# A fourth PSUM bank for the transposed scores of the last pair of heads

## The chip, the cores and the metric

The kernel runs on one core of a Trainium2 chip. The metric is the device time of one execution in microseconds (us). Three executions of the kernel before took 1078.05, 1078.21 and 1082.35 us, so the median is 1078.21 us.

The engines are named as in the profile: PE is the matrix engine TensorE, PEld its weight loads, DVE is VectorE, ACT is ScalarE, POOL is GpSimd and SP the engine that issues the DMAs. PSUM, the memory into which PE writes, has eight banks here of 128 partitions by 512 float32.

## The reference, cut to what matters

One transformer layer on x of shape (2, 1024, 512): causal attention with 32 heads of 16 columns, with rotary positions, then a layer norm, a gated feed-forward of inner width 1792, and another layer norm.

```python
scores = jnp.einsum('bqhd,bkhd->bhqk', xq, xk) * scale
scores = jnp.where(causal[None, None], scores, NEG_INF)
probs = jax.nn.softmax(scores.astype(jnp.float32), axis=-1)
out = jnp.einsum('bhqk,bkhd->bqhd', probs, xv).reshape(B, T, C)
x = _layernorm(x + out @ wo.T)
nx = x * jax.lax.rsqrt(var + RMS_EPS) * ln_w
x = _layernorm(x + (silu(nx @ gate_w.T) * (nx @ up_w.T)) @ down_w.T)
```

## The kernel before, in words

Each engine has a program of its own, and the programs meet only at semaphores. There are three stages. The first projects q, k and v, rotates q and k, and stores them. The second goes through 32 pairs of heads (16 pairs for each of the two batch rows; `STEPS` is 32). The third projects the attention's output, normalises it and runs the feed-forward in four blocks of 512 tokens (`NBLK` is 4). Float32 products are made of three matmuls of split parts (`product`, L1298).

**A pair of heads.** The scores are computed transposed, with keys on the partitions. For one head the causal triangle is cut into nine units of 512 columns (`ST_UNITS`, L82), called S0 to S8 below; the pair has 18, numbered n = 2 x unit + head. PE computes a unit for a head into a PSUM bank (`st_scores_of`, L1365): one matmul (L1376), or two where the unit joins two pieces (S6, S7, S8), and two small matmuls that add the causal mask (L1388) where the unit crosses the diagonal. ACT then takes the exponential of the whole bank into `probs` (`exps`, L848, the ACTIVATE of L855). Exponential n reads bank `st_ps[n % ST_RING]`; the ring has three banks, 4 to 6 (`ST_RING` is 3). So PE may write scores n only when exponential n - 3 is done, and that is the wait on `exp_done` in L1373.

**The values.** PE multiplies `probs` with the values (`values`, L1393, matmuls of L1413) in eight groups for each pair (`PV_GROUPS`, L104), called V0 to V7 below. Groups V0 to V3 of a pair run at the end of its own step, V4 to V7 in the next step. All accumulate in bank 7. When V7 is done, ACT copies bank 7 to `o_sb` (`output`, L858), which it does after its eighth exponential of the next pair (`COPY_AT`), and PE starts V0 of the next pair only after that copy (`o_copied`, L1402).

**The order on PE.** `step(t)` (L1419) runs through the string `ORDER`: "x" is one of the 18 scores, "p" one of the eight value groups. In steps 2 to 31 each "x" also computes scores of pair t for its row maxima (L1360, banks 0 to 3), which DVE reduces. Steps 32 and 33 have no maxima; there the two heads of a unit are computed together, at the even "x", with one wait for the later of both. Step 32 holds the scores of the 31st pair and, between them, the first output projection (`first_projection`, `project(0, s)`): four token tiles of 128 tokens, tile s into bank s (`c_ps(0, s)`). DVE adds each tile to the residual (L1142) and counts it in `sum1_done`. Step 33 holds the scores of the last pair alone, in this order with values of the pair before (V4 to V7) and of the last pair itself (V0 to V3):

S0, V4, S1, S2, V5, S3, V6, V7, S4, S5, V0, V1, S6, V2, S7, S8, V3.

After step 33 PE alternates the last pair's V4 to V7 with four groups of transposes of the normalised tokens (`turn`, L1511 and L1519), into banks 0 to 3. ACT and DVE turn those into `nx_hi` and `nx_lo` (L899, L1163), and `gate_up(0, 0, 0)` begins the feed-forward.

**ACT's program.** `for_steps(act, step)` (L146, L880) runs ACT's 32 pairs: the first four written out, the other 28 as a hardware loop of seven turns with four pairs each, where the pair's number is a register. `for_steps` is used by ACT alone.

Of the kernel before, what the change touches and what calls it, by code (L numbers as in the profile page):

```python
# [21 lines left out]
ACT = mybir.ActivationFunctionType  # L22
AX = mybir.AxisListType

P = 128
# [12 lines left out]
SCALE = float(HD) ** -0.5  # L38
# [9 lines left out]
STEPS = PAIRS_BATCH * BATCH  # L48
SLOTS = 4
# [44 lines left out]
UNITS = 2 * HEAD_UNITS  # L94
ST_RING, P_RING = 3, UNITS
# [25 lines left out]
def group_of(unit):  # L121
    return [g for g, units in enumerate(PV_GROUPS) if unit in units][0]
# [12 lines left out]
def at_columns(unit, part):  # L135

    return sum(n for _, _, n in unit[part + 1:]) * P


def at_least(engine, sem, value):  # L140

    if not isinstance(value, int) or value > 0:
        engine.wait_ge(sem, value)


def for_steps(engine, body):  # L146

    for t in range(SLOTS):
        body(t, t)
    with engine.Fori(1, STEPS // SLOTS) as i:  # L150
        for j in range(SLOTS):
            body(i * SLOTS + j, j)


class Place:
# [14 lines left out]
def layer_kernel(nc, x, xT, wqT, wkT, wvT, woT, ln_w, gateT, upT, downT, cos, sin, out):  # L170
    ctx = ExitStack()
    with ctx:
        def sem(name):
            return ctx.enter_context(nc.semaphore(name))
# [80 lines left out]
        probs = b("probs", [P, P_RING, BLK])  # L255
# [49 lines left out]
        bank = [psum[:, n, :] for n in range(8)]  # L305
# [3 lines left out]
        lead_ps = psum[:, 6:8, :]  # L309
        st_ps = bank[4:4 + ST_RING]  # L310
        o_ps = bank[7]
        y_ps = bank[0:4]
        gate_ps, up_ps = bank[4], bank[5]

# [39 lines left out]
        exp_done = sem("exp_done")  # L354
# [20 lines left out]
        sum1_done = sem("sum1_done")  # L375
# [425 lines left out]
        def _(act):  # L801
# [46 lines left out]
            def exps(t, units):  # L848
                for n in units:
                    if isinstance(t, int) and t == 0 and n == ROT_UNIT:  # L850
                        act.wait_ge(rot_lo_done, 4 * NBLK)
                    act.wait_ge(st_scores, t * UNITS + n + 1)

                    at_least(act, pv_done, (t - 1) * PV_STEP + group_of(n // 2) + 1)
                    nc.scalar.activation(probs[:, n, :], st_ps[n % ST_RING], ACT.Exp, scale=SCALE)\  # L855
                        .then_inc(exp_done, 1)

            def output(t, j):  # L858
# [10 lines left out]
            def step(t, j):  # L869
                if isinstance(t, int) and t == 0:  # L870
                    exps(t, range(0, COPY_AT // 2))
                    rotated_hi(NBLK - 1, 3)
                    exps(t, range(COPY_AT // 2, COPY_AT))
                    v_out(NBLK - 1, ST - 1, o_ps)
                else:
                    exps(t, range(0, COPY_AT))
                    output(t, j)
                exps(t, range(COPY_AT, UNITS))

            for_steps(act, step)  # L880


# [414 lines left out]
        def _(pe):  # L1297
# [50 lines left out]
            def max_scores_beside(t, n, k):  # L1348

                s, h = t % SLOTS, 1 - n % 2  # L1350
                use = (t - LEAD_STEPS) * UNITS + n
                to = max_ps[use % MAX_BANKS]
                if k == 0 and use < MAX_BANKS:
                    pe.wait_ge(proj_free, 2 + 4 * NBLK - MAX_BANKS // 2 + use // 2 + 1)
                elif k == 0:
                    pe.wait_ge(max_taken, taken_by(t) + n + 1 - MAX_BANKS)
                rows = slice(h * HALF_P, h * HALF_P + DATA)
                (qb, c), at = MAX_BESIDE[n // 2][k], max_columns(n // 2, k)
                w = max_width(qb, c)
                mm = nc.tensor.matmul(to[:, at:at + w], q_st[s][rows, qb * P:(qb + 1) * P],  # L1360
                                      k_st[s][rows, c * BLK:c * BLK + w], start=True, stop=True)
                if at + w == BLK:
                    mm.then_inc(max_scores, 1)

            def st_scores_of(t, j, own, heads, maxima=False):  # L1365

                s, unit = j % SLOTS, ST_UNITS[own]
                for part, (kb, q0, blocks) in enumerate(unit):
                    at, cut, last = at_columns(unit, part), kb == q0, part == len(unit) - 1
                    to = {h: st_ps[(2 * own + h) % ST_RING][:, at:at + blocks * P] for h in heads}  # L1370
                    if part == 0:

                        at_least(pe, exp_done, t * UNITS + 2 * own + heads[-1] + 1 - ST_RING)  # L1373
                    for h in heads:
                        rows = slice(h * HALF_P, h * HALF_P + STACK)
                        mm = nc.tensor.matmul(to[h], k_st[s][rows, kb * P:(kb + 1) * P],  # L1376
                                              q_st[s][rows, q0 * P:(q0 + blocks) * P], start=True, stop=not cut)
                        if last and not cut:
                            mm.then_inc(st_scores, 1)
                    if maxima:  # L1380
                        for k in range(part, len(MAX_BESIDE[own]) if last else part + 1):
                            max_scores_beside(t + 2, 2 * own + heads[0], k)
                    if cut:
                        for half, (cols, of) in enumerate(((slice(0, HALF_P), slice(0, HALF_P)),
                                                           (slice(0, P), slice(HALF_P, HALF_P + P)))):
                            for h in heads:
                                rows = slice(h * HALF_P, (h + 1) * HALF_P)
                                mm = nc.tensor.matmul(to[h][:, cols], pick[rows, half, :], hide_q[rows, of],  # L1388
                                                      start=False, stop=half == 1)
                                if last and half == 1:  # L1390
                                    mm.then_inc(st_scores, 1)
# [27 lines left out]
            def step(t, maxima=True, between=None):  # L1419

                if maxima:
                    pe.wait_ge(stack_in[t % SLOTS], t // SLOTS * 64 + 64)
                before = t - 2
                pe.wait_ge(m_in[before % SLOTS], before // SLOTS * 128 + 128)
                n = group = 0
                for what in ORDER:
                    if what == "x":
                        own, h = divmod(n, 2)
                        if t == LEAD_STEPS and n == 0:
                            pe.wait_ge(v_free, 2 + NBLK * ST - 1)  # L1430
                        if t == LEAD_STEPS and n == 2:
                            pe.wait_ge(max_taken, taken_by(LEAD_STEPS))
                        if maxima:
                            st_scores_of(before, before, own, (h,), maxima=True)
                        elif h == 0:
                            st_scores_of(before, before, own, (0, 1))
                            if between:
                                between(own)
                        n += 1
                    else:  # L1440
                        if group >= PV_LATE:
                            values(before, before, group - PV_LATE)
                        elif before >= 1:
                            values(before - 1, before - 1, group + PV_STEP - PV_LATE)
                        else:
                            project_v(NBLK // 2 - 1, 1, ST - 1, (group,), o_ps)
                        group += 1
# [21 lines left out]
            for tb in range(NBLK - 2, NBLK):  # L1469
                n, j = tb // 2, tb % 2  # L1470
# [154 lines left out]
```

## Time and profile before

| | before |
|---|---|
| median of three executions | 1078.21 us |
| profiled execution | 1078.91 us |
| its span, first to last instruction | 1077.1 us |
| mean granted clock of TensorE | 0.996 |
| PE busy | 1050.7 us (98%) |
| DVE busy | 769.8 us (71%) |
| ACT busy | 504.7 us (47%) |

The profile comes from one execution, 0.70 us above the median; 1.8 us of it lie outside the span. Busy times of different engines overlap. PE's share is a mean over all stages; a wait of PE is best looked for in the timeline of the stretch in which it falls.

### The profile page before, as it was taken

How to read it: one execution, taken by the hardware profiler on the slowest of the kernel's cores; microseconds unless marked ns; L12 is line 12 of the kernel's file. 1: busy time of each engine (PE TensorE's matmuls, PEld its weight loads, DVE VectorE, ACT ScalarE, POOL GpSimd, SP SyncE). 2: the span in 40 equal slices, each digit the busy share in tenths (PEclk: the TensorE clock that was granted, in tenths of full speed). 3: DMA queues.
4: the chain of work that ended last, by engine and by line, in shares of the span. 5: the costliest groups of instructions: out<-in, count | busy, mean ns of one | idle time of the engine just before them, and what ended most of it. 6: DMA issues, size and time to landing. Idle time of an engine off the chain costs nothing.

```text
span 1077.1 us, 22705 instructions
## 1 busy us (share of the span) xinstructions
PE 1050.7 (98%) x8224; PEld 782.5 (73%) x8224; DVE 769.8 (71%) x1987; ACT 504.7 (47%) x917; POOL 131.0 (12%) x231
## 2 busy tenths in 40 slices
PE   6999999999999999999989999999999999999996
PEld 5787666666666666666648888878887888878885
DVE  5667779999999999999725556476554756554444
ACT  4131128888888888888564312323132231322220
POOL 2541321000000003013110010000100001000001
PEclk9999999999999999999999999999999999999999
DMA  6776576667644467455042000111001200001001
GB/s 239 248 256 183 163 201 150 150 157 178 150 83 82 91 159 153 88 121 130 12 157 79 19 1 1 59 59 40 1 12 48 88 10 1 1 1 40 0 0 39
DMA packets 60313, 98.23 MB, mean 91 GB/s; under 512 B 9536, under 2 KB 26432, under 8 KB 60224
## 3 DMA queue, kind: packets, MB, share of 16 engines
q1 hardware_dynamic: 60224, 97.02, 33.7%
q8 instruction: 59, 0.97, 0.4%
q14 instruction: 30, 0.25, 0.1%
HBM read 58.46 MB, written 38.01 MB: 90 GB/s over the span
## 4 chain that ended last, share of the span: by engine, by line
PE 93%; DVE 4%; ACT 1%; issue 1%; DMA 1%; SPq 0%; POOLq 0%; POOL 0%; DVEq 0%; ACTq 0%
PE psum L1301 57%; PE psum L1413 15%; PE psum L1376 11%; PE psum L1360 5%; PE psum L1388 3%; PE psum L1344 1%; ACT probs L855 1%; PE psum L1519 1%; DMA x_raw<-xT 1%; DVE res L1198 1%; DVE x_lo L962 0%; DVE psum L1010 0%; DVE stats L1126 0%; DVE res L1288 0%; DVE row_max L1012 0%
## 5 line engine op out<-in xcount | busy, mean ns | idle before, releaser
L855 ACT ACTIVATE probs<-psum 128x512 f32<-128x512 f32 x576 | 303.4, 598 | 68.9 <-PE psum L1388 33.1
L1010 DVE CUSTOM_DVE_ANT_0 psum<-psum,later 128x128 f32<-128x128 f32 (+3 forms) x512 | 234.2, 521 | 16.0 <-PE psum L1344 12.9
L1376 PE MATMUL psum<-q_st,k_st 50*128 50x512 f32 (+3 forms) x768 | 219.9, 387 | 4.8 <-ACT probs L855 4.0
L1360 PE MATMUL psum<-k_st,q_st 48*128 48x512 f32 (+1 forms) x720 | 201.1, 389 | 0.0
L1376 PEld LDWEIGHTS psum<-q_st,k_st 50*128 50x128 f32 x768 | 124.4, 186 | 79.3 <-ACT probs L855 74.1
L1413 PE MATMUL psum<-probs,v_pair 128*32 128x256 f32 (+1 forms) x2816 | 179.1, 349 | 0.3 <-DVE row_max L1012 0.3
L1181 DVE TENSOR_TENSOR hid<-psum,hid 128x512 f32<-128x512 f32 x56 | 38.7, 690 | 152.7 <-PE psum L1301 152.6
L1012 DVE TENSOR_REDUCE row_max<-psum 128x1 f32<-128x512 f32 x240 | 147.5, 674 | 0.0
L912 ACT ACTIVATE hid<-psum 128x512 f32<-128x512 f32 x56 | 33.5, 598 | 208.0 <-PE psum L1301 190.1
L1388 PE MATMUL psum<-hide_q,pick 64*128 64x64 bf16 (+1 forms) x1024 | 121.0, 209 | 0.0
L1360 PEld LDWEIGHTS psum<-k_st,q_st 48*128 48x128 f32 x720 | 110.4, 186 | 1.2 <-DVE row_max L1010 1.2
L1413 PEld LDWEIGHTS psum<-probs,v_pair 128*32 128x32 f32 x2816 | 75.7, 109 | 37.7 <-ACT probs L855 6.6
L1301 PE MATMUL psum<-nx_hi,u_hi 128*128 128x512 f32 x224 | 87.4, 390 | 1.5 <-DVE hid L1181 1.5
L1301 PE MATMUL psum<-nx_hi,g_hi 128*128 128x512 f32 x224 | 88.1, 393 | 0.0
L1301 PE MATMUL psum<-nx_hi,g_lo 128*128 128x512 f32 x224 | 87.8, 392 | 0.0
L1301 PE MATMUL psum<-nx_lo,g_hi 128*128 128x512 f32 x224 | 87.7, 391 | 0.0
L1301 PE MATMUL psum<-d_hi,h_hi 128*128 128x512 f32 x224 | 87.6, 391 | 0.0
L1301 PE MATMUL psum<-d_lo,h_hi 128*128 128x512 f32 x224 | 87.6, 391 | 0.0
L1301 PE MATMUL psum<-d_hi,h_lo 128*128 128x512 f32 x224 | 87.3, 390 | 0.0
L1301 PE MATMUL psum<-nx_hi,u_lo 128*128 128x512 f32 x224 | 87.2, 389 | 0.0
L1301 PE MATMUL psum<-nx_lo,u_hi 128*128 128x512 f32 x224 | 87.2, 389 | 0.0
L1388 PEld LDWEIGHTS psum<-hide_q,pick 64*128 64x128 bf16 x1024 | 54.4, 96 | 25.9 <-issue 11.8
(122 smaller groups left out, 1636.5 us busy)
## 6 DMA issues: line engine op xcount, KB each, us to landing
qk_parts<-rot_hi SPq DMA_DIRECT2D x32, 512.0 KB, 5.3
q_st<-qk_parts SPq DMA_DIRECT2D x64, 192.0 KB, 5.2
k_st<-qk_parts SPq DMA_DIRECT2D x64, 192.0 KB, 5.8
qk_parts<-rot_lo SPq DMA_DIRECT2D x16, 512.0 KB, 6.0
attn_raw<-o_sb SPq DMA_DIRECT2D x64, 128.0 KB, 2.5
q_st<-m_turn SPq DMA_DIRECT2D x256, 2.0 KB
res<-x SPq DMA_DIRECT2D x4, 1024.0 KB, 6.0
recip<-sum_recip SPq DMA_DIRECT2D x16, 256.0 KB
```

The source lines that it names most:

```text
L855: nc.scalar.activation(probs[:, n, :], st_ps[n % ST_RING], ACT.Exp, scale=SCALE)\
L912: nc.scalar.activation(hid[:], gate_ps, ACT.Silu).then_inc(silu_done, 1)
L1010: return nc.vector.tensor_tensor_reduce(src, src, later[:, BLK - w:], 1.0, 2 * MASKED, ALU.add, ALU.max, to)
L1012: return nc.vector.tensor_reduce(to, src, AX.X, ALU.max)
L1181: nc.vector.tensor_tensor(hid[:], up_ps, hid[:], ALU.mult).then_inc(hid_done, 1)
L1198: nc.vector.tensor_tensor(z, y_ps[s], z, ALU.add).then_inc(sum2_done, 1)
L1301: mm = nc.tensor.matmul(to, left[a_], right[b_], start=first and n == 0, stop=last and n == len(PAIRS) - 1)
L1344: mm = nc.tensor.matmul(lead_ps[:, h, 0:w], q_st[t][rows, qb * P:(qb + 1) * P], k_st[t][rows, c * BLK:c * BLK + w], start=True, stop=True)
L1360: mm = nc.tensor.matmul(to[:, at:at + w], q_st[s][rows, qb * P:(qb + 1) * P], k_st[s][rows, c * BLK:c * BLK + w], start=True, stop=True)
L1376: mm = nc.tensor.matmul(to[h], k_st[s][rows, kb * P:(kb + 1) * P], q_st[s][rows, q0 * P:(q0 + blocks) * P], start=True, stop=not cut)
L1388: mm = nc.tensor.matmul(to[h][:, cols], pick[rows, half, :], hide_q[rows, of], start=False, stop=half == 1)
L1413: mm = nc.tensor.matmul(o_ps[rows:rows + 2 * HD, cols:cols + count * P].rearrange("r (q x) -> r q x", x=P), v_pair[j % 2][:, kb, h, :], we ...
```

## The change

The last pair's scores (t = 31) go round four banks, 4, 5, 6 and 2. Bank 2 held the third token tile of the first projection. Scores n of that pair go to the n % 4-th of them, and PE waits for exponential n - 4 instead of n - 3 where n is 4 or more. Ahead of S1, the first unit that writes bank 2 (n = 3), PE also waits until DVE has added the third tile (`sum1_done` at least 3). So that ACT's program can name another bank for the last pair, the last four pairs are written out after the loop, and the loop has six turns.

```diff
     for t in range(SLOTS):
         body(t, t)
-    with engine.Fori(1, STEPS // SLOTS) as i:
+    with engine.Fori(1, STEPS // SLOTS - 1) as i:
         for j in range(SLOTS):
             body(i * SLOTS + j, j)
+    for j in range(SLOTS):
+        body(STEPS - SLOTS + j, j)
...
+        LAST_BANK = 2
+        last_ps = [*st_ps, bank[LAST_BANK]]
+
+        def scores_bank(t, n):
+
+            return last_ps[n % len(last_ps)] if t == STEPS - 1 else st_ps[n % ST_RING]
+
+        def scores_before(t, n):
+
+            if t < STEPS - 1:
+                return t * UNITS + n + 1 - ST_RING
+            return t * UNITS + n + 1 - (len(last_ps) if n >= len(last_ps) else ST_RING)
...
-                    nc.scalar.activation(probs[:, n, :], st_ps[n % ST_RING], ACT.Exp, scale=SCALE)\
+                    nc.scalar.activation(probs[:, n, :], scores_bank(t, n) if isinstance(t, int) else st_ps[n % ST_RING],
+                                         ACT.Exp, scale=SCALE)\
                         .then_inc(exp_done, 1)
...
-                    to = {h: st_ps[(2 * own + h) % ST_RING][:, at:at + blocks * P] for h in heads}
+                    to = {h: scores_bank(t, 2 * own + h)[:, at:at + blocks * P] for h in heads}
                     if part == 0:

-                        at_least(pe, exp_done, t * UNITS + 2 * own + heads[-1] + 1 - ST_RING)
+                        at_least(pe, exp_done, scores_before(t, 2 * own + heads[-1]))
+                        if (t, own) == (STEPS - 1, 1):
+                            pe.wait_ge(sum1_done, LAST_BANK + 1)
```

## Rows read from the trace of the kernel before

**Rows 1.** The page's part 4: the chain that ended last, share by engine

```profile
PE 93%; DVE 4%; ACT 1%; issue 1%; DMA 1%; SPq 0%; POOLq 0%; POOL 0%; DVEq 0%; ACTq 0%
```

**Rows 2.** That chain in order of time: start us, length us, work

```profile
186.60 1.22 PE psum L1413 x26
...
198.77 1.22 PE psum L1413 x26
...
235.27 1.22 PE psum L1413 x26
...
567.59 98.31 PE psum L1301 x432
```

**Rows 3.** Busy us of engines in a stretch of the steady pairs; PEclk is granted clock

```profile
162.00:189.00 27.00, 27.00 (x360) 17.88 (x363) 26.48 (x90) 21.81 (x43) 3.77 (x10) 1.00 0.62 144
```

**Rows 4.** Timeline of PE, step 33: start us, length us; idle before and releaser

```profile
549.27 0.50 PE L1376 MATMUL psum<-q_st,k_st 50*128 50x512 f32 x2
550.53 0.50 PE L1376 MATMUL psum<-q_st,k_st 50*128 50x512 f32 x2 [0.76 <-ACT probs L855]
...
551.07 0.84 PE L1413 MATMUL psum<-probs,v_pair 128*32 128x128 f32 x12
551.90 0.50 PE L1376 MATMUL psum<-q_st,k_st 50*128 50x512 f32 x2
...
552.42 1.29 PE L1413 MATMUL psum<-probs,v_pair 128*32 128x128 f32 x28
553.65 0.50 PE L1376 MATMUL psum<-q_st,k_st 50*128 50x512 f32 x2
...
555.02 0.50 PE L1376 MATMUL psum<-q_st,k_st 50*128 50x512 f32 x2 [0.76 <-ACT probs L855]
...
555.54 1.07 PE L1413 MATMUL psum<-probs,v_pair 128*32 128x256 f32 x16
556.55 0.33 PE L1376 MATMUL psum<-q_st,k_st 50*128 50x128 f32 x2
...
557.14 0.64 PE L1413 MATMUL psum<-probs,v_pair 128*32 128x256 f32 x8
557.97 0.38 PE L1376 MATMUL psum<-q_st,k_st 50*128 50x256 f32 x2 [0.19 <-ACT probs L855]
...
559.39 0.44 PE L1376 MATMUL psum<-q_st,k_st 50*128 50x384 f32 x2 [0.76 <-ACT probs L855]
...
559.97 2.73 PE L1413 MATMUL psum<-probs,v_pair 128*32 128x256 f32 x24
562.63 1.06 PE L1519 MATMUL psum<-ident,attn 128*128 128x128 f32 x4
...
565.56 0.66 PE L1519 MATMUL psum<-ident,attn 128*128 128x128 f32 x4
```

**Rows 5.** Timeline of ACT in the same step

```profile
548.43 1.08 ACT L855 ACTIVATE probs<-psum 128x512 f32<-128x512 f32 x2 [0.34 <-PE psum L1388]
549.88 1.09 ACT L855 ACTIVATE probs<-psum 128x512 f32<-128x512 f32 x2 [0.37 <-PE psum L1376]
...
553.84 0.59 ACT L867 COPY o_sb<-psum 128x512 f32<-128x512 f32 x1
...
557.32 1.08 ACT L855 ACTIVATE probs<-psum 128x512 f32<-128x512 f32 x2 [0.58 <-PE psum L1376]
```

**Rows 6.** Timeline of DVE: the sum of the third token tile

```profile
537.21 0.69 DVE L1142 TENSOR_TENSOR res<-psum,res 128x512 f32<-128x512 f32 x1 [2.67 <-PE psum L1301]
```

**Rows 7.** PE alone in two stretches: length, busy us, matmuls, granted clock, DMA

```profile
547.00:551.00 4.00, 2.95 (x38) 1.00 1.05 397
...
560.00:563.50 3.50, 3.50 (x30) 0.51 0.00 0
```

**Rows 8.** The page's part 6: DMA issues, KB each, us to landing

```profile
attn_raw<-o_sb SPq DMA_DIRECT2D x64, 128.0 KB, 2.5
...
down_sb<-downT SPq DMA_DIRECT2D x1, 3584.0 KB, 13.5
```

## The prediction

> **What bounds the kernel now.** I read the chain of work that ended last first. PE holds 93% of it [rows 1], so only what lets PE go on sooner can move the end. The same chain in order of time shows where PE is not held up by anybody: from 567.59 us on it is one piece of 98.31 us of feed-forward matmuls [rows 2], and in the steady pairs PE is busy 27.00 of 27.00 us [rows 3]. Neither stage is touched by a bank of the last pair. So I looked at the only place that uses the new bank, step 33, in the timelines of PE and ACT. PE stands there four times, each time released by an exponential: 0.76 us ahead of S2 (550.53), 0.76 ahead of S5 (555.02), 0.19 ahead of S7 (557.97) and 0.76 ahead of S8 (559.39) [rows 4]. That is 2.47 us. The reason is the ring: a unit of two heads takes two of three banks, so PE may begin it only when the first exponential of the unit before is over, and the second exponential alone, some 0.5 us, must cover the new scores, which need 0.61 us from their first matmul to their exponential without a mask (549.27 to 549.88) and 0.77 with two pieces and a mask (556.55 to 557.32) [rows 4, 5]. Step and ACT wait for one another in turn.
>
> Right behind it a second loss shows: the granted clock is 0.51 in 560.00 to 563.50, the lower of its two levels (1.2 instead of 2.4 GHz) [rows 7], under V3 and V4 (24 matmuls from 559.97) and the first transposes (562.63) [rows 4].
>
> **The change part by part.** First the four waits. With four banks unit u needs the exponentials of unit u - 2 alone, both done well before. I carry the step forward with the distances between starts in [rows 4]; exponentials in pairs take 1.09 us and end with the second [rows 5].
> - S1 stays at 549.27: its wait is for the first exponential, as before (the formula keeps the ring of three below n = 4). S2 can follow S1's 0.50 us, at 549.77, since the exponentials of S0 end at 548.43 + 1.08 = 549.51. Gained so far 0.76.
> - V5 follows 0.54 later (550.31), S3 0.83 later (551.14; the exponentials of S1 end at 549.88 + 1.09 = 550.97), V6 and V7 0.52 later (551.66), S4 1.23 later (552.89).
> - The copy of bank 7 waits for V7. Before, it came 0.13 us behind V7's end (552.42 + 1.29 = 553.71, copy at 553.84); now V7 ends at 552.95, the copy is at 553.08 and over at 553.08 + 0.59 = 553.67. ACT, free from its eighth exponential at 553.00 at the latest (S3 at 551.14, 0.77, then 1.09), waits some 0.1 us for it. That is a new wait, on ACT, with the exponentials of S4 queued behind it; they start by 553.67.
> - S5 follows S4 after 0.61 (its old start less the idle: 555.02 - 0.76 - 553.65), at 553.50; V0 and V1 0.52 later, at 554.02, behind the copy's end by 0.35, so they don't wait. S6 1.01 later, at 555.03; it needs S4's exponentials, over by 553.67 + 1.09 = 554.76. V2 0.59 later, at 555.62.
> - S7 follows V2's 0.64, at 556.26; S5's exponentials are over by about 555.8, back to back with S4's. S8 follows 0.66 later (559.39 - 0.76 - 557.97), at 556.92; S6's exponentials start 0.77 behind S6 at 555.80 and end at 556.89, just in time. V3 follows 0.58 later, at 557.50, against 559.97.
>
> The step thus ends 2.47 us earlier, the sum of the four idles: I cost the new waits at nothing, with margins of 0.35 us at V0 and nearly none at S8. The bounds: if each unit from S6 on waits for ACT, only the first two idles go, 1.52 us; from the other side, small overlaps of pipelined ends could give 0.2 more.
>
> Second the clock. What PE does at the low level costs more there: V3 and V4 take 562.63 - 559.97 = 2.66 us, where 16 such matmuls took 1.01 (555.54 to 556.55), so 24 take 1.51: 1.15 lost; the first transposes take 1.06 where the later ones take 0.66 (565.56): 0.40 lost [rows 4]. Together 1.55 us. Before the fall PE had been idle for 2.47 of the 10.70 us from S1 to V3; with the waits gone it has next to none. The steady pairs, with PE busy throughout, show 1.00 [rows 3]. So I take the 1.55 as gained; the bounds are 0 (the fall comes as before) and, if it comes under denser work, a loss of 0.2: a stretch of 3.50 us at half speed [rows 7] costs at most 1.75, against the 1.55 paid now. An earlier stretch with PE busy only 2.95 of 4.00 us kept the clock at 1.00 [rows 7], so idle alone does not settle it, and this term is the least sure.
>
> The Trainium skill, in TensorE: Matmul & The Clock Gate (A second HAM failure mode: psum-queue depth-cycling), says that short idles between groups of matmuls that go round PSUM banks make the clock swing between its levels; by that rule the low stretch goes with the waits. The same page (What you observe) says that the point at which the clock changes differs from run to run; by that the fall may come in another place though the step is denser, which is the first rival below. The trace agrees with the first only in part, by its four idles ahead of the fall and the 1.00 of the earlier stretch.
>
> Third, what else is added. The wait on `sum1_done` ahead of S1 stands on PE's queue with the rest of PE's program behind it; DVE's third sum ended at 537.21 + 0.69 = 537.90 [rows 6], 11 us earlier, so it costs one more instruction at most, under 0.1 us, beside PE's V4. ACT's loop loses a turn and gains four written pairs: the steps with ACT written out and those in its loop show the same period, 198.77 - 186.60 = 12.17 us for the third and fourth pair, and (235.27 - 198.77) / 3 = 12.17 across the loop's start [rows 2]. So entering and form cost nothing; PE's work hides it, and ACT has 5.2 of 27.00 us idle there [rows 3]. DMAs keep their order; the two stores of the last outputs are issued earlier along with their copies.
>
> Behind step 33 nothing is late next: V4 to V7, the transposes, `nx_hi`, `nx_lo` and the first gate products all follow one another from PE, and bank 2's last exponential (n = 15) is one that V6 waits for anyway, ahead of the transposes into that bank. From 567.59 all work moves along.
>
> Sum: 1078.91 - 2.47 - 1.55 = 1074.89 us for an execution like the profiled one. That one lies 0.70 above the median of the runs shown (1078.21); less this, the forecast is 1074.2.
>
> **The rivals.**
> - The clock still falls, there or a little later. For it: the earlier gaps without a fall show that idle is not the whole condition, and the work of step 33 has no maxima beside it, so it stays thinner than the steady pairs' even without idle. Against it: PE no longer stands. The waits alone give 1078.21 - 2.47 = 1075.7.
> - The waits only change place. ACT becomes the bound: nine pairs of exponentials at about 1.0 us back to back (an estimate, 1.08 less a little overlap) and the copy of 0.59 take 9.6 us, from 548.43 to 558.0, as late as PE comes to V3 (557.50), so any longer latency from scores to exponential at S6 to S8 puts the wait back there. For it: the margin at S8 is 0.03 us. Against it: every such wait stays smaller than the old one, since one more bank is free. With 1.52 and no change of the clock the time is 1076.7; with less, up to no change at all, 1078.2.
> - Slower: ACT leaves its loop at pair 28, near 500 us, and goes on in code that it has not run; if it must wait for it there, PE's next scores wait for the exponentials and DVE for the maxima. Nothing in the trace prices that: before, ACT left its loop only after the last pair, where it was waiting for PE anyway. The nearest rows are landings of DMAs, 2.5 us for a small one and 13.5 for the longest [rows 8]. ACT's slack in a step is 5.2 / 27.00 x 12.17 = 2.3 us [rows 2, 3], so a small one is hidden, and the change is slower only from a stall of about 2.3 + 4.0 = 6.3 us on; the longest gives 1074.2 + 13.5 - 2.3 = 1085.4. Against it: the entry into the loop, also new code, showed no stall.
>
> **How the numbers follow.** Forecast (both terms) 0.55, at 1073.4 to 1075.2; the low clock stays 0.25, 1075.0 to 1076.4; waits that change place 0.15, 1076.4 to 1078.3; slower 0.05. The range of 8 in 10 goes from 1072.7 (0.2 more from overlaps, and a median that lies a little lower) to 1077.9. A change of 0.5%, 5.4 us, is about what a measurement of this kernel can tell from none: 1072.8 and below would be faster by that measure, which takes more than both terms, 0.08; above 1083.6 takes the long stall, 0.04; the rest, 0.88, lies within.
>
> **What would show it.** In the profile after, PE's timeline of the last pair has no idle of 0.76 us ahead of S2, S5 and S8; V3 starts about 8.23 us behind S1, where it was 10.70; ACT's exponentials run back to back from S2 on but for some 0.1 us at the copy. The granted clock is 1.00 until PE's last matmul, and V3 with V4 takes 1.5 us. The feed-forward's piece of 98.31 us is unchanged in length. I am wrong if idles of over 0.3 us remain ahead of S6 to S8, if the clock is low in a stretch of 3.5 us, or if the pairs at 500 us have a longer period than 12.17.

## The result, and the profile after

| | before | after |
|---|---|---|
| median, first series (8 runs each) | 1078.31 us (1078.01 to 1082.35) | 1074.16 us (1073.08 to 1075.37) |
| profiled execution | 1078.91 us | 1073.60 us |
| its span | 1077.1 us | 1071.8 us |
| mean granted clock | 0.996 | 0.997 |
| forecast | | 1074.2 us (1072.7 to 1077.9) |

The ratio is 0.996, with a 95% interval of 0.995 to 0.997. The change makes the kernel 0.4% faster, and the forecast lies 0.04 us from the median. Two of its terms were wrong all the same, in opposite directions, as the experiments show below; in the two later series that ran the changed kernel again, the gain was 3.1 and 3.0 us, not 4.15.

The timeline of PE through the last pair after the change, the rows that answer [rows 4] (start us, length us, engine, line, work; idle before and its releaser in brackets):

```profile
547.00 0.50 PE L1395 MATMUL psum<-q_st,k_st 50*128 50x512 f32 x2 [0.21 <-ACT probs L871]
...
548.54 0.73 PE L1395 MATMUL psum<-q_st,k_st 50*128 50x512 f32 x4
...
549.30 0.84 PE L1432 MATMUL psum<-probs,v_pair 128*32 128x128 f32 x12
550.21 0.49 PE L1395 MATMUL psum<-q_st,k_st 50*128 50x512 f32 x2
...
550.74 1.29 PE L1432 MATMUL psum<-probs,v_pair 128*32 128x128 f32 x28
551.96 0.50 PE L1395 MATMUL psum<-q_st,k_st 50*128 50x512 f32 x2
...
552.38 0.47 PE L1395 MATMUL psum<-q_st,k_st 50*128 50x512 f32 x2
...
552.88 1.07 PE L1432 MATMUL psum<-probs,v_pair 128*32 128x256 f32 x16
553.88 0.33 PE L1395 MATMUL psum<-q_st,k_st 50*128 50x128 f32 x2
...
554.47 0.64 PE L1432 MATMUL psum<-probs,v_pair 128*32 128x256 f32 x8
555.04 0.38 PE L1395 MATMUL psum<-q_st,k_st 50*128 50x256 f32 x2
...
556.30 1.50 PE L1432 MATMUL psum<-probs,v_pair 128*32 128x256 f32 x24
557.73 0.66 PE L1538 MATMUL psum<-ident,attn 128*128 128x128 f32 x4
```

No bracket stands behind S0's any more: the idles of 0.76, 0.76, 0.19 and 0.76 us of [rows 4] are gone. S1 and S2 have become one row of four matmuls at 548.54. V3 with V4, the 24 matmuls, take 557.73 - 556.30 = 1.43 us instead of 2.66, and the first transposes 0.66 instead of 1.06.

The timeline of ACT, which answers [rows 5]:

```profile
547.61 1.08 ACT L871 ACTIVATE probs<-psum 128x512 f32<-128x512 f32 x2 [0.26 <-PE psum L1407]
549.07 3.04 ACT L871 ACTIVATE probs<-psum 128x512 f32<-128x512 f32 x6 [0.38 <-PE psum L1395]
552.07 0.59 ACT L884 COPY o_sb<-psum 128x512 f32<-128x512 f32 x1
552.60 5.19 ACT L871 ACTIVATE probs<-psum 128x512 f32<-128x512 f32 x10
```

The six exponentials after the first pair and the last ten run without a pause; before they came in twos, with a pause ahead of all but one of these. From 549.00 to 558.00 us ACT is now busy 8.65 and PE 8.91 of 9.00 us, where it was 7.15 and 7.28 in the kernel before: both are nearly full.

The clock in two stretches of the changed kernel (length, busy us and instructions of PE, PEld, DVE, ACT, POOL, granted clock, DMA share and GB/s), to be laid beside [rows 7], and the feed-forward's piece of the chain, beside [rows 2]:

```profile
547.00:551.00 4.00, 3.93 (x59) 2.16 (x63) 1.65 (x4) 3.36 (x8) 0.00 (x0) 1.00 1.05 396
...
560.00:563.50 3.50, 3.50 (x38) 2.50 (x31) 2.05 (x4) 2.35 (x5) 0.00 (x0) 1.00 0.00 0
```

```profile
562.28 98.31 PE psum L1318 x432
```

PE is busy 3.93 of 4.00 us where it was 2.95, and the clock is at its upper level where it was at the lower. These are the same stretches of time; in the second one the work has moved on to later transposes and the first gate products. The feed-forward is as long as before, 98.31 us.

### The profile page after: what moved, and what is told of

It is laid out like the page before. It is cut to its first block, busy times and chain, and to the rows that moved or that the text cites. A ratio compares the mean times of both kernels' runs of the same rounds, so it can differ in the third digit from the quotient of the medians.

```text
span 1071.8 us, 22628 instructions
## 1 busy us (share of the span) xinstructions
PE 1048.3 (98%) x8224; PEld 782.0 (73%) x8224; DVE 769.9 (72%) x1987; ACT 503.7 (47%) x917; POOL 130.7 (12%) x231
## 4 chain that ended last, share of the span: by engine, by line
PE 94%; DVE 4%; ACT 1%; issue 1%; DMA 1%; SPq 0%; POOLq 0%; POOL 0%; DVEq 0%; ACTq 0%
PE psum L1318 57%; PE psum L1432 15%; PE psum L1395 12%; PE psum L1377 6%; PE psum L1407 3%; PE psum L1361 1%; PE psum L1538 1%; DMA x_raw<-xT 1%; DVE res L1215 1%; DVE x_lo L979 0%; ACT probs L871 0%; DVE psum L1027 0%; DVE stats L1143 0%; DVE res L1305 0%; DVE row_max L1029 0%
```

## Where 5.3 us went between the two profiled executions

Starts read from the timelines of all profiles, in us from the span's start; the last column is the step that the change is about, from the last pair's first exponential to the first gate product:

| kernel | first exp., 31st pair | first exp., last pair | first transpose | first gate product | last pair to gate | clock low in |
|---|---|---|---|---|---|---|
| before | 524.60 | 548.43 | 562.63 | 567.34 | 18.91 | 560.0 to 563.5 |
| after | 523.97 | 547.61 | 557.73 | 562.03 | 14.42 | none |
| e1, ACT written out only | 525.10 | 548.77 | 561.48 | 565.77 | 17.00 | none |
| e2, before with idles filled | 524.60 | 548.44 | 561.43 | 565.73 | 17.29 | none |
| e3, early units only | 524.42 | 548.10 | 559.45 | 563.74 | 15.64 | none |
| e4, after again | 525.14 | 548.87 | 560.32 | 564.62 | 15.75 | 548.5 to 552.0 |
| e5, more banks | 524.63 | 547.37 | 557.38 | 561.69 | 14.32 | none |
| e6, late units only | 525.18 | 549.08 | 564.92 | 569.22 | 20.14 | 548.0 to 558.5 |
| e7, all of ACT written out | 525.13 | 548.82 | 560.28 | 564.59 | 15.77 | 548.5 to 552.0 |
| e8, after, third | 524.47 | 548.69 | 559.56 | 563.86 | 15.17 | 546.5 to 550.0 |
| e9, more banks again | 525.85 | 548.59 | 558.60 | 562.90 | 14.31 | none |
| e10, after with tail filled | 524.65 | 548.34 | 558.46 | 562.76 | 14.42 | none |
| e11, before filled in both places | 525.44 | 549.28 | 562.28 | 566.58 | 17.30 | none |

The first column moves by up to 1.9 us between executions, and so does the first exponential of all (156.65 us after, 158.54 in e9): the difference arises in the first stage, which the change does not touch, so times are best taken from differences. The first gate product came 5.31 us earlier in the profiled execution after than in the one before. By the table that is 2.58 us of waits (17.00 against 14.42), 0.6 us from ACT's written-out pairs (0.29 in the last pair, 17.29 against 17.00; 0.17 from the 31st pair's first exponential to the last pair's, 548.44 - 524.60 = 23.84 against 548.77 - 525.10 = 23.67; 0.13 in the pairs up to there), 1.62 us of low clock (18.91 against 17.29) that this one execution before had and this one after had not, and 0.5 us of an earlier start (first exponential of all at 157.13 before and 156.65 after). The execution e2 stands here for a kernel before without low clock: up to the fall its exponentials start within 0.02 us of those of the kernel before.

## The experiments

**e1: the loop alone.** What the two lines in ACT's program do without the bank:

```diff
-        last_ps = [*st_ps, bank[LAST_BANK]]
+        last_ps = list(st_ps)
...
-                        if (t, own) == (STEPS - 1, 1):
-                            pe.wait_ge(sum1_done, LAST_BANK + 1)
```

> Only ACT's last four pairs are written out; the last pair keeps three banks and the old waits. Theory (waits 2.5 to 2.9 us, clock 1.55): the four idles of PE ahead of S2, S5, S7 and S8 stay, and the low clock behind them may stay too; the time is 1078.3 less at most 0.3 us for quicker waits of ACT at the end of the 31st pair, so 1078.0 to 1078.3. Rival (the written-out pairs carry a good part of the 4.15 us): 1077.3 or less.

Measured: 1077.20 us (1076.13 to 1079.23, 12 runs), ratio to the kernel before 0.9988 (0.9978 to 0.9998). That is below what my theory said, 1078.0 or more, and in the range of the rival. Beside it the kernel before took 1078.28. Part of the difference is the clock: it was low in 2 of these 12 runs and in 18 of the 30 beside them, counted as told under e8. Among the runs counted as high the medians are 1076.93 (10 runs) against 1077.65 for the kernel before (12 runs), so 0.7 us of it does not come from the clock. PE's timeline of this kernel shows how it comes:

```profile
549.70 0.50 PE L1393 MATMUL psum<-q_st,k_st 50*128 50x512 f32 x2
550.88 0.50 PE L1393 MATMUL psum<-q_st,k_st 50*128 50x512 f32 x2 [0.68 <-ACT probs L871]
...
551.42 0.84 PE L1430 MATMUL psum<-probs,v_pair 128*32 128x128 f32 x12
...
555.24 0.49 PE L1393 MATMUL psum<-q_st,k_st 50*128 50x512 f32 x2 [0.68 <-ACT probs L871]
...
556.77 0.33 PE L1393 MATMUL psum<-q_st,k_st 50*128 50x128 f32 x2
...
557.36 0.64 PE L1430 MATMUL psum<-probs,v_pair 128*32 128x256 f32 x8
558.11 0.39 PE L1393 MATMUL psum<-q_st,k_st 50*128 50x256 f32 x2
...
559.46 0.44 PE L1393 MATMUL psum<-q_st,k_st 50*128 50x384 f32 x2 [0.68 <-ACT probs L871]
```

and ACT's:

```profile
557.46 1.09 ACT L871 ACTIVATE probs<-psum 128x512 f32<-128x512 f32 x2 [0.51 <-PE psum L1393]
```

Every idle is still there, but 0.68 us long instead of 0.76, and ahead of S7 0.11 (558.11 - 557.36 - 0.64) instead of 0.19: the exponential starts 557.46 - 556.77 = 0.69 us behind S6, not 0.77 as in the loop [rows 4, 5]. Each wait of PE for ACT is 0.08 us shorter. Why a written-out ACT instruction answers sooner is not shown; that its waits name constants instead of a register is the obvious difference.

**e7: no loop at all.**

```diff
-    for t in range(SLOTS):
-        body(t, t)
-    with engine.Fori(1, STEPS // SLOTS - 1) as i:
-        for j in range(SLOTS):
-            body(i * SLOTS + j, j)
-    for j in range(SLOTS):
-        body(STEPS - SLOTS + j, j)
+    for t in range(STEPS):
+        body(t, t % SLOTS)
```

> The changed kernel with all 32 pairs of ACT written out, no loop. Theory: an exponential in the loop starts some 0.08 us later behind its scores than a written-out one, which counts only where PE waits for ACT, in the last two pairs, already written out; time as the changed kernel within 0.3 us, and the span from the second pair's first exponential to the 31st pair's stays at 354.0 us. Rival (each turn of the loop costs PE time): that span falls by 0.1 us for each of the six turns, to 353.4.

Measured: 1074.84 us (1073.75 to 1076.21, 8 runs); the changed kernel beside it (e8) took 1075.11. From the second pair's first exponential to the 31st's it took 525.13 - 171.10 = 354.03 us, the changed kernel 523.97 - 169.95 = 354.02. The theory holds: in the steady pairs PE is full and ACT's slower answer costs nothing. The loop's 0.08 us counts only where PE waits for ACT.

**e3 and e6: the bank's freedom for a part of the units.** In both the banks are those of the change; only the wait differs. e3:

```diff
-            return t * UNITS + n + 1 - (len(last_ps) if n >= len(last_ps) else ST_RING)
+            return t * UNITS + n + 1 - (len(last_ps) if len(last_ps) <= n < 12 else ST_RING)
```

> The changed kernel, but from S6 on a unit again waits for the first exponential of the unit before; only S2 to S5 use the fourth bank's freedom. Theory: the idles of 0.76 us ahead of S2 and S5 are gone, those ahead of S7 and S8 (0.19 and 0.76) stay; 1074.2 + 0.95 = 1075.1 if the clock stays high and 1076.7 if it falls. Rival (the waits only change place): the idles ahead of S7 and S8 grow to about 1.5 us, 1076 or more at the high clock.

Measured: 1075.25 us (1074.18 to 1078.08, 12 runs), ratio 0.9974 (0.9962 to 0.9987). PE's timeline:

```profile
554.73 0.33 PE L1395 MATMUL psum<-q_st,k_st 50*128 50x128 f32 x2 [0.28 <-ACT probs L871]
...
557.42 0.45 PE L1395 MATMUL psum<-q_st,k_st 50*128 50x384 f32 x2 [0.68 <-ACT probs L871]
```

Ahead of S2 and S5 no idle of that size is left. Ahead of S6 there is a new one of 0.28, ahead of S8 the 0.68 of the written-out kernel, and the step takes 15.64 - 14.42 = 1.22 us longer than in the changed kernel, against 0.95 expected: the 0.28 ahead of S6 was not in the expectation, so a small part of the waits does change place. The waits that are left do not grow to 1.5 us; the rival falls.

e6 is the other half, `n >= 12` in place of `n >= len(last_ps)`.

> The changed kernel, but only S6 to S8 use the fourth bank's freedom; S2 to S5 wait as before. From the first exponential of the last pair to the first gate product, at the high clock, the written-out kernel took 17.01 us, the early variant 15.64 and the changed kernel 14.42. If the waits add up, the late variant takes 17.01 - (15.64 - 14.42) = 15.8. If a gain of the first two waits is what makes the later ones matter, it takes 16.5 or more. The clock may fall in any execution and adds 1.3 to 1.6 us.

Measured: 1076.06 us (1074.74 to 1080.78, 8 runs), ratio 0.9982 (0.9969 to 0.9996). Its profile can't tell 15.8 from 16.5 us, since the clock was low for 10 us in it, as this view shows (columns as above):

```profile
544.00:548.00 4.00, 3.20 (x44) 1.56 (x40) 2.24 (x6) 2.98 (x6) 3.14 (x6) 1.00 0.90 306
...
548.50:558.50 10.00, 9.31 (x78) 4.26 (x76) 1.42 (x4) 4.93 (x10) 0.00 (x0) 0.50 0.61 224
```

Its six runs with a mean clock of 0.997 or more have a median of 1075.54 us, the ten such of e1 1076.93: 1.4 us, where adding up asks for 1.2 and the rival for 0.5 or less. The two ran in different series, in which such runs of the kernel before took 1077.58 and 1077.65. That speaks for adding up, but starts alone differ by more than the 0.7 between the two, so it is not shown.

**e4 and e8: the changed kernel again.**

> The changed kernel once more, on the chip of these runs: 1074.2, with the clock at 1.00 from the last pair's scores to the feed-forward. If the low stretch only came by chance in the one execution profiled before, a second profile may show it here, and the time is 1075.7.

Measured: 1075.15 us (1073.22 to 1076.56, 7 runs), ratio 0.9967 (0.9951 to 0.9983). The low clock is back, earlier. PE alone (length, busy us, instructions, granted clock, DMA share, GB/s):

```profile
544.00:548.00 4.00, 3.20 (x44) 1.00 0.91 311
548.50:549.00 0.50, 0.50 (x10) 0.64 1.05 406
549.00:552.00 3.00, 3.00 (x24) 0.50 1.05 391
...
552.50:560.00 7.50, 7.49 (x121) 1.00 0.42 123
```

Ahead of the fall PE had been busy 3.20 of 4.00 us: this is the end of the 31st pair, where the change leaves PE's waits for the three banks in place. In the profile after, PE was busy 3.20 of 4.00 us at the same place too (542.74 to 546.74), and the clock stayed up; so this idle does not bring a fall in every execution. The low stretch itself lies under the last pair's V4, S1 and S2; from 552.50 us on the last pair ran at the upper level. The step took 15.75 instead of 14.42 us, 1.33 for the fall.

> The changed kernel beside the three above, on the same chip: 1074 to 1075 at the median, 14.4 us from the last pair's first exponential to the first gate product where the clock is high, some 1.3 to 1.6 more in an execution in which it falls. In the runs so far a mean granted clock of 0.996 or less, which goes with such a fall, showed in 6 of 15 executions of the changed kernel and 18 of 30 of the kernel before; if the change keeps the clock high, it is 2 of 7 or fewer here, and most of the executions of the kernel before show it.

Measured: 1075.11 us (1073.43 to 1076.72, 6 runs), ratio 0.997 (0.9958 to 0.9982); again a low stretch, from 546.5, and a mean clock of 0.996 or less in 3 of 6 runs. So the change does not keep the clock high. Each run's mean granted clock is recorded, and in the 13 profiles here 0.996 or less goes with a low stretch in this part and 0.997 or more with none. The limit is narrow: the mean also holds a low stretch behind PE's last matmul, which lasts from 4.4 us (e9) to 7.0 us (e2), against some 3.4 us for a fall, so the counts may be off by a few. By that count the clock fell in 37 of 61 runs of the kernel before (three series that list it) and 9 of 21 of the changed kernel.

**e2, e10 and e11: filling the idle.** Two score matmuls into unused banks are put where PE waits, so that it stands for less time while no wait is shorter. e2, on the kernel before (e11 adds the same ahead of the 31st pair's S8; e10 has that one alone, on the changed kernel):

```diff
+                        if t == STEPS - 1 and own in (2, 5, 8):
+                            pe.wait_ge(sum1_done, ST)
+                            for h in heads:
+                                rows = slice(h * HALF_P, h * HALF_P + STACK)
+                                nc.tensor.matmul(bank[2 + h], k_st[s][rows, kb * P:(kb + 1) * P],
+                                                 q_st[s][rows, 0:BLK], start=True, stop=True)
                         at_least(pe, exp_done, t * UNITS + 2 * own + heads[-1] + 1 - ST_RING)
```

> The kernel before, with two more score matmuls of 512 columns into the unused banks 2 and 3 ahead of S2, S5 and S8 of the last pair, where PE stood for 0.76 us; they take about 0.45 us each time, so they fit into the idle. If the low clock comes from PE's idle in this step, the granted clock stays at 1.00, V3 with V4 takes 1.5 us instead of 2.66, and the time is 1078.3 - 1.55 = 1076.8 with the exponentials' waits unchanged. If the fall does not hang on these idles, the stretch at the low clock stays and the time is 1078.3.

Measured: 1077.80 us (1076.18 to 1082.21, 12 runs), ratio 1.0003 (0.9991 to 1.0014). That is neither of the two times expected. Low clock in 4 of 12 runs, against 18 of 30 of the kernel before beside it: fewer, not none, and too few runs to be sure of the difference. Its profile shows the step at the upper level, 17.29 us, with the old waits.

> The changed kernel with two more score matmuls into the unused banks 0 and 1 ahead of the 31st pair's S8, where PE stands for 0.68 us; they take about 0.45 us and fit into the idle, so no wait is shorter. If idle at this place lets the clock fall, the share of executions with a mean clock of 0.996 or less drops from 9 of 21 to 0 or 1, and the median is that of the high executions, 1074.0 to 1074.3. If the share hangs on something else, it stays at two fifths and the median at 1074.2 to 1075.1.

Measured: 1074.36 us (1073.89 to 1075.47, 5 runs), ratio 0.9965 (0.9951 to 0.9978). The fill stands in the idle, and S8's start does not come sooner behind S7's (546.30 - 544.95 = 1.35 us, as 545.57 - 544.22 in the changed kernel). It takes only a part of it: 0.45 of the 0.68 us are left.

```profile
544.95 0.38 PE L1401 MATMUL psum<-q_st,k_st 50*128 50x256 f32 x2
...
545.45 0.40 PE L1394 MATMUL psum<-q_st,k_st 50*128 50x512 f32 x2
546.30 0.44 PE L1401 MATMUL psum<-q_st,k_st 50*128 50x384 f32 x2 [0.45 <-ACT probs L871]
```

Low clock in none of 5 runs.

> The kernel before with its idles filled in both places: ahead of the 31st pair's S8 and ahead of S2, S5 and S8 of the last pair, each with two more score matmuls into unused banks. Filled in the last pair alone, 4 of 12 executions showed a mean clock of 0.996 or less, against 26 of 46 unfilled. If idle of PE is the cause, 0 to 2 here and a median of 1077.3 to 1077.6; if not, a third to a half and 1077.8 to 1078.3.

Measured: 1077.60 us (1076.47 to 1079.05, 11 runs), ratio 0.999 (0.9981 to 0.9999). Low clock in 1 of 11 runs, against 37 of 61 unfilled (11 of 15 in the same series).

**e5 and e9: the 31st pair's tail, a better version.** In the changed kernel PE still stands 0.11, 0.68 and 0.21 us ahead of the 31st pair's S7 and S8 and the last pair's S0. The tiles in banks 0 to 2 have been added by then, so the last two units can go to these and to bank 6:

```diff
+        LATE_BANKS = {14: 0, 15: 1, 16: 6, 17: 2}
...
-                        at_least(pe, exp_done, scores_before(t, 2 * own + heads[-1]))
-                        if (t, own) == (STEPS - 1, 1):
-                            pe.wait_ge(sum1_done, LAST_BANK + 1)
+                        at_least(pe, exp_done, max(scores_before(t, 2 * own + h) for h in heads))
+                        if t == STEPS - 2 and own >= 7:
+                            pe.wait_ge(sum1_done, 2 if own == 7 else 3)
```

`scores_before` then gives the last exponential that read the same bank.

> The changed kernel, and the 31st pair's last two units also go to banks whose token tiles DVE has added by then: S7 to banks 0 and 1, S8 to banks 6 and 2; each unit waits only for the last exponential that read its banks. In the trace of the changed kernel PE stands 0.11, 0.68 and 0.21 us ahead of that pair's S7 and S8 and the next pair's S0. Theory (only PE's waits for a bank count): these 1.0 us go, and the feed-forward begins 0.85 to 1.15 us earlier than in the changed kernel at the same clock. Rival (ACT is the bound there already): its exponentials stand in line, and less than 0.4 us is gained.

Measured: 1073.24 us (1072.97 to 1073.62, 5 runs), ratio to the kernel before 0.9955 (0.9941 to 0.9969); the changed kernel beside it took 1075.11, and 1074.17 in its three runs without a fall. The timelines of PE and of ACT:

```profile
546.30 0.50 PE L1408 MATMUL psum<-q_st,k_st 50*128 50x512 f32 x2
...
548.54 0.50 PE L1408 MATMUL psum<-q_st,k_st 50*128 50x512 f32 x2 [0.20 <-ACT probs L884]
```

```profile
544.29 7.29 ACT L884 ACTIVATE probs<-psum 128x512 f32<-128x512 f32 x14 [0.50 <-PE psum L1408]
```

S0 starts without an idle, and ACT runs 14 exponentials in a row across both pairs. From the 31st pair's first exponential to the first gate product it is 561.69 - 524.63 = 37.06 us against 562.03 - 523.97 = 38.06 in the changed kernel: 1.00 us gained, as the theory of PE's waits says. A small idle of 0.20 has come up ahead of S2, where ACT now decides.

> The kernel with more banks for the 31st pair's last units again, for the share of executions in which the clock falls: so far none of 5, against 9 of 21 of the changed kernel and 26 of 46 of the kernel before (counted by a mean granted clock of 0.996 or less). If PE's idle of 1.0 us at the end of the 31st pair lets it fall, none or one here, and the median is 1073.2 to 1073.5. If it was luck, two fifths of the executions show it, and the median is 1073.5 to 1074.5 with some at 1075.

Measured: 1073.53 us (1072.53 to 1074.44, 5 runs), ratio 0.995 (0.9937 to 0.9964). Low clock in none of 5, none of 10 with e5.

## Why the forecast was right, and where its steps were wrong

- **The four waits, 2.47 us.** The mechanism was right: PE's row of S1 and S2 in one piece, and ACT's six exponentials in one, show that with four banks the second exponential alone need not cover the scores. The size, 2.58 measured (17.00 in e1 against 14.42 after), is near the forecast in part by luck, as the two do not count the same. In e1 the idles left to take are 0.68 + 0.68 + 0.11 + 0.68 = 2.15 us, since the written-out ACT has shortened each. The other 0.43 come mostly from units that follow closer than I took from the old starts: V5 starts 549.30 - 548.54 = 0.76 us behind S1, where e1 without its idle has 551.42 - 549.70 - 0.68 = 1.04, and S5 comes 552.38 - 551.96 = 0.42 us behind S4, not 0.61. So V3 starts 556.30 - 548.54 = 7.76 us behind S1, not 8.23.
- **The new waits at nothing.** Right: the copy of bank 7 stands 552.07 between exponentials that end at 549.07 + 3.04 = 552.11, and V0 follows S5 without an idle. The wait for the third tile shows no idle.
- **ACT's written-out pairs at nothing.** Wrong, by 0.6 us on the good side. I compared the period of steady pairs in the loop and out of it, [rows 2], where PE is full and a slower answer of ACT is covered; I should have asked for the latency from scores to exponential, which counts where PE waits for ACT. It is 0.69 us out of the loop and 0.77 in it (e1).
- **The clock, 1.55 us.** The price was right (1.62 in the pair of profiles, 1.33 in e4), but taking it as gained was wrong. The clock falls in 9 of 21 runs of the changed kernel, so what the median gains is nearer the difference of the shares, (37/61 - 9/21) x 1.6 = 0.3 us, and with 21 runs that difference is itself uncertain. One profile of the kernel before stood for all its executions, and e4, e6 and e8 show falls that begin in other places.
- **The rivals.** "The clock still falls" was the case for two fifths of the runs. "The waits only change place" did not come: the idles of over 0.3 us that would have shown it are not there. The slower rival did not come either: near 500 us, where ACT leaves the loop, no pause of ACT is longer than 0.55 us and from its first exponential behind one copy of bank 7 to that behind the next it takes 505.38 - 493.30 = 12.08 us, no more than 12.17; e1 and e7 lose nothing.

The terms with what was measured, 2.58 + 0.6 + 0.3, give 3.5 us, where the forecast had 4.0. By series the gain was 4.15 (first), 3.13 (with e4) and 3.00 (with e8); weighted by the 8, 7 and 6 runs of the changed kernel that is 3.5 us. The first series had fewer falls after the change, 2 of 8 against 7 of 13 in the other two. That the forecast came within 0.04 us of its median is luck.

**What lets the clock fall.** The counts point to PE's idle at the end of the 31st pair. Where it is taken away (e5, e9) or filled in part (e10), there is no fall in 15 runs. Where it is kept, in the other kernels that have ACT's last pairs written out, there are 9 in 21 (the changed kernel), 5 in 12 (e3), 3 in 8 (e7), 2 in 8 (e6) and 2 in 12 (e1). On the kernel before, with the waits kept but filled in both places, it is 1 of 11 against 37 of 61. So it seems to be how thin PE's work is, and not the waits as such. That is not shown to be the whole condition, since the same idle passes without a fall in most executions. The Trainium skill, in TensorE: Matmul & The Clock Gate (A second HAM failure mode: psum-queue depth-cycling), says that short idles between groups of matmuls that go round PSUM banks make the clock swing; e10 and e11 agree, as only idle was filled there, while e1 agrees less: it keeps nearly all the idle of the kernel before, 0.08 us less at each wait, and yet its clock fell in only 2 of 12 runs, against 18 of 30 beside it. The same page (What you observe) says that the point at which matmuls change from slow to fast differs from run to run; here the points at which they become slow differ too: the low stretches begin at 546.5, 548.0, 548.5 and 560.0 us.

How long a fall lasts stays open as well. Of the 61 runs of the kernel before, six took over 1081 us, all with a mean clock of 0.995 or less; none of the 21 of the changed kernel took more than 1076.72. No profile shows one of the six; the one of e6, with 1080.78 us, has a low stretch of 10 us.

## What to carry to other kernels

Where one engine hands banks to another in twos, a ring of three lets only one of two operations cover the next; one more bank, borrowed where it has come free, removed the wait whole here, and the same can be done at the next place where PE stands. A term that rests on a clock seen in one execution should be weighed by how many executions show it, before it goes into the sum. And a loop's cost is to be read where the other engine waits for the looping one, not where it is covered.

## What was not expected of the hardware

- An ACT instruction in a hardware loop started 0.08 us later behind the matmul that it waits for than the same instruction written out: 0.77 against 0.69 us from S6's start to its exponential.
- The granted clock fell to its lower level though PE was busy 3.20 of 4.00 us just before (e4, e6), and in one execution (e6) it stayed there for 10 us of work that kept PE busy 9.31 of 10.00. The falls cost between 1.3 and 1.6 us where they last 3.5 (1.62 before, 1.33 in e4); in e6 the step took 20.14 us.
